# A decoder layer with product-key experts: a new order of an expert unit's steps, and output biases added by a matmul

### What is the reference?

```python
x = layernorm(x + self_attn(x) @ Wo.T + bo)
x = layernorm(x + cross_attn(ctx, x) @ Wo2.T + bo2)
# feed-forward
scores, indices = topk of product keys, 8 per head, 4 heads
down, up = down_embed[indices], up_embed[indices]
w = einsum('btd,bthkd->bthk', x, down)
w = silu(w) * softmax(scores)
experts = einsum('bthk,bthkd->btd', w, up)
mlp = (silu(x @ Wg.T) * (x @ Wu.T)) @ Wd.T
x = layernorm(x + mlp + experts)
```

### What was edited?

A unit now has 16 steps. Two dots run ahead, not four. Three rows of a unit (`HELD`) are added in the next unit, between its dots and its score operations, and waits for small operations are placed behind a long operation. The validity mask is multiplied into the softmax once for all units. The step counts of the MLP chunks and of the places in attention are new. The two output biases are each cut into three bf16 rows once, at the kernel's start, and a matmul of a 3-row block of ones with them opens each bank of the output projections; GpSimd's adds are gone.

```diff
@@ -68,27 +68,33 @@
 EUNITS = TT * EH
-STEPS = 2 * TOPK + 2
-AHEAD = 4
+STEPS = 2 * TOPK
+AHEAD = 2
+HELD = 3
+DOTS = TOPK - AHEAD
+SCORED = DOTS + 1
+WEIGHED = DOTS + AHEAD + HELD - 1
 NOW_UNITS = 9
-EARLY = 2
+EARLY = 4
 NOW_STEPS = NOW_UNITS * STEPS
-NOW = NOW_UNITS * TOPK
-MLP_STEPS = [10] + [14] * 11
+NOW = NOW_UNITS * TOPK - HELD
+MLP_STEPS = [8] + [13] * 8 + [12] * 3
 assert len(MLP_STEPS) == CHUNKS - TT and sum(MLP_STEPS) == NOW_STEPS + EARLY
 ROTATIONS = 2 * CC
-PLACES = ([7]
-          + [2, 2]
+PLACES = ([2]
+          + [0, 2]
           + [2, 2, 2, 2, 2, 2, 2, 2, 2, 2, 2, 0]
-          + [4, 4, 4, 4, 4, 4, 4, 4, 4, 4, 4, 4]
-          + [3]
-          + [0, 0, 0, 14]
+          + [4, 4, 4, 4, 4, 4, 4, 4, 4, 4, 4, 3]
+          + [2]
+          + [0, 0, 0, 8]
           + [0, 0, 0, 0]
-          + [5, 5, 4, 2]
-          + [3]
-          + [2, 2, 2, 1])
+          + [5, 5, 4, 3]
+          + [2]
+          + [2, 2, 1, 1])
 START, FIRST_ROTATION = 0, 1
...
@@ -142,7 +148,8 @@
     unit, s = divmod(steps, STEPS)
-    return unit * TOPK + max(0, s - TOPK - 2) // 2 * 2
+    held = (s > DOTS) + (s > SCORED) + (s > SCORED + 2)
+    return max(0, unit * TOPK - HELD + held + max(0, s - WEIGHED - 1)) // 2 * 2
...
@@ -333,8 +342,8 @@
                              (keysT[:, :, :, :].rearrange("p a m k -> p (a m k)"), keys),
-                             (bo_all[:, :], rows[0:1, :].to_broadcast([P, D])),
-                             (bo2_all[:, :], rows[1:2, :].to_broadcast([P, D])),
+                             (x2[0:3, 0, :], rows[0:1, :].to_broadcast([3, D])),
+                             (x2[0:3, 1, :], rows[1:2, :].to_broadcast([3, D])),
                              (bv2_all[:, :], rows[2:3, :].to_broadcast([P, D])),
...
@@ -583,13 +592,16 @@
                     pe.wait_ge(k2_ready, at(b, 1, 1))
+                if n % TT == 0:
+                    pe.wait_ge(o_taken, at(b, 8, n + CC))
+                mm(dst, lhsT=ones3[:, :], rhs=biases3[n // TT][:, :], start=True, stop=False)
                 for h in range(2):
...
                         last = mm(dst[:, h * 256:(h + 1) * 256], lhsT=attnT[:, c, n % TT * P:(n % TT + 1) * P], rhs=w[:, c, :],
-                                  start=(c == 0), stop=(c == CC - 1))
+                                  start=False, stop=(h == 1 and c == CC - 1))
                 last.then_inc(oproj_done, 1)
...
@@ -904,6 +916,7 @@
             def clear_links():
+                dve.wait_ge(dve_chain, count[0])
                 dve.sem_clear(dve_chain)
...
@@ -988,7 +1001,8 @@
                 dst = xres[:, t, :] if n < TT else x2[:, t, :]
-                dve.wait_ge(xb_ready if n < TT else xb2_ready, at(b, TT, t + 1))
+                if n == 0:
+                    dve.wait_ge(x_in, at(b, 16, 16))
                 dve.wait_ge(oproj_done, at(b, 8, n + 1))
...
@@ -1047,6 +1061,8 @@
                                      bc(einv[:, :, :].rearrange("p t h -> p (t h)"), 2, [P, TT * EH, TOPK]), ALU.mult))
+                mark(v.tensor_tensor(soft_last[:, :, :], soft[:, :, :], invalid[:, :, :], ALU.mult))
+                link(v.tensor_tensor(soft[:, :, :], soft[:, :, :], valid[:, :, :], ALU.mult))
...
@@ -1058,58 +1074,87 @@
+            def add_row(b, q, e):
+                t, h = divmod(q, EH)
+                g = q * TOPK + e
+                e += h * TOPK
+                first_of_tile = h == 0 and e < 2
+                if first_of_tile and e == 0 and q < NOW_UNITS and earlier(b):
+                    dve.wait_ge(out_done[t], at(b, 16, 0))
+                if not first_of_tile:
+                    dve.wait_ge(rows_used, at(b, GATHERS, g - 1))
+                row, weight = rowsG[:, g % SLOTS, D:EROW], gvalid[:, t, e:e + 1]
+                if first_of_tile and e == 1:
+                    v.tensor_scalar(y3odd[:, :], row, weight, None, ALU.mult).then_inc(rows_used, 1)
+                else:
+                    dst = y3[:, t, :] if e % 2 == 0 else y3odd[:, :]
+                    base = x2[:, t, :] if first_of_tile and q < NOW_UNITS else dst
+                    v.scalar_tensor_tensor(out=dst, in0=row, scalar=weight, in1=base, op0=ALU.mult,
+                                           op1=ALU.add).then_inc(rows_used, 1)
+                if e == EH * TOPK - 1:
+                    dve.wait_ge(rows_used, at(b, GATHERS, g + 1))
+                    link(v.tensor_tensor(y3[:, t, :], y3[:, t, :], y3odd[:, :], ALU.add))
...
                 part = slice(h * TOPK, (h + 1) * TOPK)
-                if s < TOPK - AHEAD:
-                    ins = dot(b, q, s + AHEAD)
-                    if s == TOPK - AHEAD - 1:
-                        link(ins)
-                elif s == TOPK - AHEAD:
-                    link(v.tensor_tensor(act_in[:, t, part], dots[:, t, part], valid[:, t, part], ALU.mult))
+                def held_row(e):
+                    if q > 0 and (sums_here or q <= NOW_UNITS):
+                        add_row(b, q - 1, e)
+                if s < DOTS:
+                    mark(dot(b, q, s + AHEAD))
+                elif s == DOTS:
+                    scored = count[0]
+                    held_row(TOPK - 3)
+                    dve.wait_ge(dve_chain, scored)
+                    mark(v.tensor_tensor(act_in[:, t, part], dots[:, t, part], valid[:, t, part], ALU.mult))
+                elif s == SCORED:
+                    scored = count[0]
+                    held_row(TOPK - 2)
+                    dve.wait_ge(dve_chain, scored)
                     v.tensor_tensor(act_in[:, t, part], act_in[:, t, part], wlast[:, t, part],
                                     ALU.add).then_inc(act_in_ready, 1)
-                elif s <= TOPK:
+                elif s == SCORED + 1:
                     if q + 1 < EUNITS:
-                        dot(b, q + 1, s - TOPK + AHEAD - 1)
-                elif s == TOPK + 1:
+                        mark(dot(b, q + 1, 0))
+                elif s == SCORED + 2:
+                    held_row(TOPK - 1)
+                    if q >= NOW_UNITS:
+                        dve.wait_ge(act_in_ready, at(b, EUNITS, q + 1))
+                        mark(v.tensor_tensor(gall[:, t, part], act_in[:, t, part], soft[:, t, part], ALU.mult))
+                        mark(v.tensor_tensor(glast[:, t, part], act_in[:, t, part], soft_last[:, t, part], ALU.mult))
+                elif s == WEIGHED:
                     dve.wait_ge(silu_ready, at(b, EUNITS, q + 1))
                     if q < NOW_UNITS:
-                        link(v.tensor_tensor(gall[:, t, part], act_out[:, t, part], soft[:, t, part], ALU.mult))
+                        mark(v.tensor_tensor(gvalid[:, t, part], act_out[:, t, part], soft[:, t, part], ALU.mult))
+                        mark(v.tensor_tensor(glast[:, t, part], act_out[:, t, part], soft_last[:, t, part], ALU.mult))
+                        weighed = count[0]
+                        if q + 1 < EUNITS:
+                            mark(dot(b, q + 1, 1))
+                        dve.wait_ge(dve_chain, weighed)
                     else:
-                        mark(v.tensor_tensor(gall[:, t, part], act_in[:, t, part], soft[:, t, part], ALU.mult))
                         link(v.tensor_scalar(act_out[:, t, part], act_out[:, t, part], 1.0, None, ALU.add))
-                        link(v.reciprocal(act_out[:, t, part], act_out[:, t, part]))
-                        link(v.tensor_tensor(gall[:, t, part], gall[:, t, part], act_out[:, t, part], ALU.mult))
-                    ins = v.tensor_tensor(gvalid[:, t, part], gall[:, t, part], valid[:, t, part], ALU.mult)
-                    if sums_here:
-                        link(ins)
-                    else:
-                        ins.then_inc(weights_ready, 1)
-                        dve.wait_ge(weights_ready, q - NOW_UNITS + 1)
-                    mark(v.tensor_tensor(glast[:, t, part], gall[:, t, part], gvalid[:, t, part], ALU.subtract))
+                        mark(v.reciprocal(act_out[:, t, part], act_out[:, t, part]))
+                        inverted = count[0]
+                        if q + 1 < EUNITS:
+                            mark(dot(b, q + 1, 1))
+                        dve.wait_ge(dve_chain, inverted)
+                        ins = v.tensor_tensor(gvalid[:, t, part], gall[:, t, part], act_out[:, t, part], ALU.mult)
+                        if sums_here:
+                            mark(ins)
+                        else:
+                            ins.then_inc(weights_ready, 1)
+                        link(v.tensor_tensor(glast[:, t, part], glast[:, t, part], act_out[:, t, part], ALU.mult))
                 elif sums_here:
-                    e = s - TOPK - 2
...
+                    add_row(b, q, s - WEIGHED - 1)
+                    if q == EUNITS - 1 and s == STEPS - 1:
+                        for e in range(TOPK - HELD, TOPK):
+                            add_row(b, q, e)
...
@@ -1220,6 +1265,17 @@
```

(46 more changed lines are left out.)

### Where does the old version spend its time?

One profiled execution on the slowest core, in us unless ns is written; L12 is line 12 of the kernel. 1 busy time (PEld: TensorE's weight loads), 2 busy tenths in 40 slices (PEclk: granted clock), 3 DMA queues, 4 the chain that ended last, 5 costly groups with the idle time before them and its releaser, 6 DMA issues.

```text
span 3249.5 us, 48255 instructions
## 1 busy us (share of the span) xinstructions
PE 2971.9 (91%) x16112; PEld 1630.5 (50%) x16112; DVE 2691.0 (83%) x7406; ACT 624.3 (19%) x1025; POOL 1263.2 (39%) x1125
## 2 busy tenths in 40 slices
PE   7999989998989988899898998989989999899975
PEld 3664446643466434654356444664446544466432
DVE  5259898898979988898887989879898898988974
ACT  0321023210231013210132101331013210232011
POOL 2005633255322653126441463404633156232563
PEclk9999999999999999999999999999999999999997
DMA  4116744366433764247541574425744267433653
GB/s 149 47 50 199 255 132 124 106 202 228 129 99 126 220 218 121 71 148 250 193 120 67 175 252 156 137 80 191 253 146 127 77 218 251 128 118 115 196 171 93
DMA packets 214519, 498.59 MB, mean 153 GB/s; under 512 B 90000, under 2 KB 91408, under 8 KB 212208
## 3 DMA queue, kind: packets, MB, share of 16 engines
q0 software_dynamic: 150016, 281.21, 28.7%
q1 hardware_dynamic: 64240, 214.08, 19.0%
HBM read 734.14 MB, written 8.39 MB: 229 GB/s over the span
## 4 chain that ended last, share of the span: by engine, by line
DVE 38%; PE 32%; DMA 13%; issue 13%; ACT 2%; POOL 1%; DVEq 0%; SPq 0%; POOLq 0%; ACTq 0%
DMA rowsG<-table_dram,idx 12%; DVE rowsG L1057 5%; DVE nmax L935 4%; PE T L427 3%; DVE y L1108 3%; DVE y3odd L1108 3%; PE OM L553 3%; PE OM L591 3%; PE OM L560 3%; PE S L489 2%; DVE top1i L1011 2%; PE OM L619 2%; PE T L619 2%; PE S L527 2%; PE T L591 2%
## 5 line engine op out<-in xcount | busy, mean ns | idle before, releaser
L1254 POOL DMA_INDIRECT rowsG<-table_dram,idx x1024 | 1149.5, 1123 | 1242.2 <-DVE y L1108 767.5
L1057 DVE CUSTOM_DVE_ANT_0 rowsG<-rowsG,x 128x512 f32<-128x512 f32 x1024 | 667.8, 691 | 166.3 <-DMA rowsG<-table_dram,idx 158.9
L661 PE MATMUL S<-ring,qT 128*128 128x512 f32 x1024 | 467.8, 600 | 18.8 <-DVE qT L1146 18.8
L650 PE MATMUL T<-actT,ring 128*128 128x512 f32 x1024 | 450.7, 593 | 0.0
L650 PE MATMUL OM<-actT,ring 128*128 128x512 f32 x1024 | 449.9, 592 | 0.0
L1108 DVE SCALAR_TENSOR_TENSOR y<-rowsG,gvalid,y 128x512 f32<-128x512 f32 x460 | 342.8, 745 | 0.0
L1108 DVE SCALAR_TENSOR_TENSOR y3odd<-rowsG,gvalid,y3odd 128x512 f32<-128x512 f32 x453 | 337.0, 744 | 0.0
L661 PEld LDWEIGHTS S<-ring,qT 128*128 128x128 f32 x1024 | 196.1, 192 | 271.0 <-issue 247.6
L650 PEld LDWEIGHTS OM<-actT,ring 128*128 128x128 f32 x1024 | 194.6, 190 | 245.2 <-issue 245.2
L650 PEld LDWEIGHTS T<-actT,ring 128*128 128x128 f32 x1024 | 193.9, 190 | 242.0 <-issue 241.1
L427 PE MATMUL T<-xT,ring 128*128 128x512 f32 x512 | 242.3, 623 | 19.7 <-DMA ring<-pieces_dram 16.3
(11 more groups left out here) (196 smaller groups left out, 4275.7 us busy)
## 6 DMA issues: line engine op xcount, KB each, us to landing
ring<-pieces_dram SPq DMA_DIRECT2D x336, 512.0 KB, 4.7
rot<-actT SPq DMA_DIRECT2D x128, 128.0 KB, 3.0
rowsG<-table_dram,idx POOLq DMA_INDIRECT x1024, 4.9
xT<-x_feat_dram SPq DMA_DIRECT2D x8, 1024.0 KB, 8.3
xres<-x_tok_dram SPq DMA_DIRECT2D x8, 1024.0 KB, 11.0
out_dram<-y POOLq DMA_DIRECT2D x32, 256.0 KB, 2.7
ctxT<-ctx_feat_dram SPq DMA_DIRECT2D x8, 240.0 KB, 11.7
bo_all<-rows_dram SPq DMA_DIRECT2D x2, 256.0 KB, 5.3
```

The lines of the kernel that those rows point to most:

```text
L650: last = mm(gu_banks[k % 2][side], lhsT=w[:, c, (k % 2) * P:(k % 2 + 1) * P], rhs=actT[:, c, :], start=(c == 0), stop=(c == CC - 1))
L661: last = mm(accs[t], lhsT=hid[k % 2][:, t * P:(t + 1) * P], rhs=w, start=(k == 0), stop=(k == CHUNKS - 1))
L1057: return v.tensor_tensor_reduce(out=rowsG[:, g % SLOTS, 0:D], in0=rowsG[:, g % SLOTS, 0:D], in1=x2[:, t, :], scale=1.0, scalar=0.0, op0=AL ...
L1254: g.indirect_dma_start(out=rowsG[:, n % SLOTS, :], out_offset=None, in_=table, in_offset=bass.IndirectOffsetOnAxis(ap=idx[:, t, e:e + 1], ...
```

### How fast was the old version?

| | before |
|---|---|
| median of 3 runs | 3254.49 us (3246.9 to 3257.71) |
| the profiled execution: its own time, and its span | 3251.25 us, 3249.5 us |
| granted TensorE clock, mean | 0.977 |
| TensorE matmul busy | 2971.9 us (91%) |
| VectorE busy | 2691.0 us (83%) |
| GpSimd busy | 1263.2 us (39%) |
| ScalarE busy | 624.3 us (19%) |
| share of the chain that ended last: VectorE, TensorE, DMA, issue | 38%, 32%, 13%, 13% |

### Faster or slower?

Faster: a run takes 2.2% less time than it did.

The changed kernel takes 3179.43 us (median of 4 runs, 3175.34 to 3183.0) against 3252.45 us before: a ratio of 0.9775, 95% interval 0.9753 to 0.9797. 73 us went.

What follows compares the result with a forecast made beforehand. VectorE was taken to bound the kernel where the change acts, with TensorE's limit close behind in the MLP stretch. Minus 32, minus 60, minus 16, plus 20 gave minus 88 us: 3166 us, range 3100 to 3225.

Steps and rivals of the forecast that it cites:

- VectorE bounds the MLP stretch: MLP stretch: VectorE busy 119.72 of 135 us, TensorE's matmuls need about 124, so about 11 us per batch can go.
- Small operations: Each unit: interleaved with long operations and one fewer, they save some 0.4 us; 6 us per batch, perhaps 4 showing.
- Row waits: VectorE's waits for gathered rows: slots come free in three portions, so 60 of 158.9 us go.
- Three adds moved out of the MLP and five steps from the batch's start: This work returns in attention, partly under TensorE; 2 us per batch saved, 16 us in the sum.
- GpSimd's bias adds: GpSimd loses these adds, which VectorE hardly waited for; no saving was entered in the sum.
- Opening matmuls: Eight added per batch, about 0.43 us each, six exposed: 2.5 us per batch, 20 us in all.

### Why the prediction came out right

The forecast was 3166 us in a range of 3100 to 3225; the kernel took 3179.43 us, 73 us less than before. A batch is told below by four stretches of TensorE: the MLP from chunk 5 on, the start (from the next batch's first query projection to its first scores), from there to the maxima, and the rest of attention. The main cause is the new order of a unit's steps: with the order alone, and GpSimd still adding the biases, the kernel took 3170.72 us against 3253.41, 83 us less. The bias change alone, a matmul of three bias rows opening each output bank in place of GpSimd's adds, gave 8 us in the old order (3245.03 against 3253.41), and on top of the new order it costs 9 us (3179.43 against 3170.72).

- *VectorE bounds the MLP stretch, and TensorE's 124 us is the limit, some 11 us per batch away.* The limit was right, the room was not. The stretch went from 128.5 us per batch to 123.6, with TensorE busy all through it: 4.9 us, not 11. The 11 came from a window of 135 us that ran some 12 us into the next batch's start. Nothing that VectorE saved beyond the 4.9 showed in the stretch: with the waits uncovered and no rows held for the next unit, VectorE's waits for rows over the whole run were 69 us below those of the full change, and the stretch stayed at 123.6.
- *Small operations: some 0.4 us per unit, of which about two thirds show, 32 us in all.* The saving per unit is there and larger than forecast: the small operations of a unit in the MLP stretch fell from 0.96 to 0.34 us, 0.62 us, or some 45 us of VectorE's time over 72 such units, an estimate from one unit of each kernel; the 56 units in attention have other operations and are not in it. What it is worth in the kernel's time is shown for one part: with each wait for a small operation put back ahead of the long operation that covered it, the kernel took 3198.11 us, so the covering is worth 19 us. What the fewer operations are worth was not tried.
- *Row waits: 60 us go, since slots come free in portions.* The waits fell by 50 us (158.9 to 109.0), but the reason given for it falls. In the MLP stretch, per batch, they went only from 12.6 to 10.6 us, 14 us in seven batches. Another 14 lie in the last batch's MLP (48.3 to 34.2 us), and the kernel's tail from there on is 15.1 us shorter; 22 lie in the start and in attention (22.6 to 0.7 us). When no rows were held on top of the uncovered waits, so that slots came free in one run again, the waits for rows fell from 99.0 to 40.1 us, the fewest of all, and the time was 3203.02 us, no faster. So holding rows makes such waits; that only two dots run ahead was kept in that run.
- *Three adds moved out of the MLP and five steps from the batch's start: 16 us.* The adds are worth nothing in the MLP: with them back there the stretch stayed at 123.6 us. With two steps at the start instead of seven in the old order, the start lost 4.6 us a batch of its 23.7 in the profiled execution, but the kernel took 3241.71 us against 3249.84, 8 us less: some of it comes back in attention, and that execution was the shortest of ten. In the new order, with GpSimd's adds kept, the start lost 5.4 us a batch, 38 us in seven, more than the whole term; what the moved steps alone are worth in that order was not tried.
- *GpSimd's bias adds, which VectorE hardly waited for.* This step failed. VectorE does not wait for them in any row of waits; it is held inside its own instruction: an addition of 0.69 us took 5.68 while four adds ran. Without them, and without the matmuls that replace them, the new order takes 3155.13 us, and with them 3170.72: the adds cost 15.6 us there. In the old order they cost about 33 us, an estimate from the 8 us gained by replacing them and the 24.3 us price of the matmuls.
- *Opening matmuls: 20 us.* The forecast took six of eight per batch to show, at 0.43 us each. Measured 24.3 us (3179.43 against 3155.13 with neither matmuls nor adds), 0.38 us for each of the 64. The part that I took for hidden was not: in the second projection the first opening matmul put 0.41 us on TensorE's path (3.96 to 4.37 us from the sums' transposes to the output weights) and the other three 1.34 together (31.92 to 33.26 us from there to the similarities).

That the sum came out within 14 us was in good part luck: a term with a wrong reason, the row waits, met a term left at nothing, GpSimd's adds, and a start that gained more than its term. Worked from the stretches, the order alone brings 4.0 us in the MLP and 5.4 at the start in each of seven batches and 16.4 in the tail: 82 of the 83 us measured. The falls of TensorE's clock behind its waits went with them: the granted clock averaged 0.94 in the start and 0.93 to the maxima in batches 3 to 8, a mix of 2.4 and 1.2 GHz, and 1.00 in both after the change. No run acts on the clock alone, so its share of the 73 us is open. The two ways to unload the start, fewer steps and no adds, do not add up: with fewer steps it is 19.1 us in the old order, without adds 18.6, and TensorE needs 17.3.

What stays open: which part of the new order brings the MLP stretch to TensorE's limit. Neither the covered waits nor the held rows are needed for it (124.3 us with the waits uncovered, 123.6 with no rows held as well), and without both the kernel was still 47 us faster than before (3203.02 against 3249.84). Left are the fewer small operations, two dots ahead in place of four, and the new step counts of the chunks and of the places in attention; these were not tried apart.

### What carries over to other kernels?

An engine's busy time can hold a wait: when two instructions of the same shape differ by a factor of eight, look at what the neighbouring engine ran at that moment before you call its work free. Work out the next engine's own floor for the stretch first; it says how much of a saving can show, and why two remedies for one delay do not add up. Moving a cheap addition from an idle engine to the one that now bounds is paid in full: here 24.3 us of matmuls for 15.6 us of adds.

### What did the runs show of the hardware?

A series of GpSimd tensor operations without gaps held one VectorE operation until the last of them (5.68 us against 4.94 for four adds); in the changed kernel with the adds put back, the two took turns in one batch, and each of three VectorE operations lost about 1.06 us. What decides between the two was not tried. VectorE's idle time ahead of dots for which the profile names no releaser went from 4.9 us (six times) to 24.9 us (six times); it was 22.6 to 29.8 us in every run with the new order and 3.9 to 5.6 in those with the old one. In one batch it was seen right after the last product with the gate, where the batch loop jumps back. Why it grew was not tried; in the start stretch VectorE had the time to spare, as TensorE was busy all through it. TensorE's granted clock fell to 0.50, 1.2 GHz, during a wait of 6.3 us, and eight score matmuls behind it took 2.09 us against 1.14 at 2.4 GHz.
